# Router logits and bias products placed behind the first unit's maxima in the head of an attention and experts kernel

### Which function is being tuned?

```python
xn = _layernorm(x, axis=-1)
x = x + _L0_attn_ref(xn, ...) + _L0_ffn_ref(xn, ...)
# attention
latent_kv = x @ w_kv_down
kv = latent_kv @ w_kv_up
q = (x @ w_q).reshape(Bx, Tx, N_HEAD, HEAD_SIZE)
att = softmax(where(causal, q k^T * scale, -inf))
y = (att @ v).reshape(Bx, Tx, HD) @ w_out
# experts
logits = xt @ Wg.T
top1 = jnp.argmax(logits, axis=-1)
h = gelu((xhat * s_e + b_e) @ w1 + bb1)
out = h @ w2 + bb2          # kept where top1 == e
```

### What was edited?

On TensorE the logits and the bias products move from in front of the maximum products of unit 0 to behind them, and so do the values of unit 0. They are written into the bank `bl` in place of `st[0][0]`. The first scores wait for the copy of the logits ahead of their second group. On VectorE the first round of maxima stands ahead of the low parts of inputs 2 and 3, the copy of the logits behind the maxima, and the statistics of tiles 0 to 3 behind the choice of the expert.

```diff
-            dve.wait_ge(v_xn, B)
-            statistics(xn, range(0, TT))
             low_queries_of(0, 0)
             low_keys_of(0, 0, bl)
+            maxima(0, 0)
             low_inputs(2)
             low_inputs(3)
+            maxima(0, 1)
+            maxima(0, 2)
+            low_queries_of(1, 1)
             dve.wait_ge(p_logit, 1)
-            nc.vector.tensor_copy(bias_h[:], st[0][0][:, 2 * P:2 * P + G])
-            nc.vector.tensor_copy(logit[:]..., st[0][0][:, P:P + NT * E]).then_inc(v_logit, 1)
-            step(-1, 7, -1, norm=False)
+            nc.vector.tensor_copy(bias_h[:], bl[:, 2 * P:2 * P + G])
+            nc.vector.tensor_copy(logit[:]..., bl[:, P:P + NT * E]).then_inc(v_logit, 1)
+            low_keys_of(1, 1, bq)
             choose()
-            statistics(xn, range(4, 8))
+            dve.wait_ge(v_xn, B)
+            statistics(xn, range(0, 2 * TT))
...
# TensorE, logits(): both groups of products go to bl instead of st[0][0]
-                    mm(st[0][0][:, P + t * E:P + (t + 1) * E], xnT[:, t * P:(t + 1) * P], cols8[:, 0, :],
+                    mm(bl[:, P + t * E:P + (t + 1) * E], xnT[:, t * P:(t + 1) * P], cols8[:, 0, :],
...
# TensorE, scores()
                     if g == 1 and (not isinstance(u, int) or u > 1):
                         pe.wait_ge(v_r, u - 1)
+                    elif g == 1 and u == 0:
+                        pe.wait_ge(v_logit, 1)
...
# TensorE, step()
                 if first:
-                    project_v(kn)
                     columns()
-                    logits()
                     pe.wait_ge(v_fold, 5)
...
                     if first:
-                        pe.wait_ge(v_logit, 1)
                         pe.wait_ge(v_xl, B)
+                        pe.wait_ge(v_cols, 1)
                     else:
                         pe.wait_ge(a_e, 6 * (u + 1))
                     max_round(1 - i, 2)
+                if first:
+                    project_v(kn)
+                    pe.wait_ge(v_k, 1)
+                    logits()
```

More of the change, by code:

```diff
@@ L625, in _ @@
             nc.vector.tensor_copy(cols8[:].rearrange("p a e -> p (a e)"), st[0][0][:, 0:3 * E]).then_inc(v_cols, 1)
-            dve.wait_ge(v_xn, B)
-            statistics(xn, range(0, TT))
             low_queries_of(0, 0)
             low_keys_of(0, 0, bl)
+            maxima(0, 0)
             low_inputs(2)
             low_inputs(3)
+            maxima(0, 1)
+            maxima(0, 2)
+            low_queries_of(1, 1)
             dve.wait_ge(p_logit, 1)
-            nc.vector.tensor_copy(bias_h[:], st[0][0][:, 2 * P:2 * P + G])
-            nc.vector.tensor_copy(logit[:].rearrange("p t e -> p (t e)"), st[0][0][:, P:P + NT * E]).then_inc(v_logit, 1)
-            step(-1, 7, -1, norm=False)
+            nc.vector.tensor_copy(bias_h[:], bl[:, 2 * P:2 * P + G])
+            nc.vector.tensor_copy(logit[:].rearrange("p t e -> p (t e)"), bl[:, P:P + NT * E]).then_inc(v_logit, 1)
+            low_keys_of(1, 1, bq)
             choose()
-            statistics(xn, range(4, 8))
+            dve.wait_ge(v_xn, B)
+            statistics(xn, range(0, 2 * TT))
             for k in range(HEAD):
@@ L740, in logits @@
                 for g in range(G):
-                    c = st[0][0][:, 2 * P + g:2 * P + g + 1]
+                    c = bl[:, 2 * P + g:2 * P + g + 1]
                     mm(c, w1b.rearrange("p e h -> p (e h)")[:, g * P:(g + 1) * P], ones[:, 0:1], start=True, stop=False)
```

### What does the profiler show before the change?

One profiled execution on the slowest core, in us unless ns is written; L12 is line 12 of the kernel. 1 busy time (PEld: TensorE's weight loads), 2 busy tenths in 40 slices (PEclk: granted clock), 3 DMA queues, 4 the chain that ended last, 5 costly groups with the idle time before them and its releaser, 6 DMA issues.

```text
span 412.5 us, 8593 instructions
## 1 busy us (share of the span) xinstructions
PE 388.1 (94%) x2828; PEld 264.1 (64%) x2828; DVE 293.5 (71%) x848; ACT 246.1 (60%) x467; POOL 219.6 (53%) x357
## 2 busy tenths in 40 slices
PE   1988799999999999999999999999999998999996
PEld 0577566666666666666666666666666665744674
DVE  4865696888777777777777777777777776386874
ACT  1714466666666666666666666666666665784771
POOL 4011565666666666666666666666666666641431
PEclk9966899999999999999999999999999999999999
DMA  8200000001000000020000000210000000200011
GB/s 234 55 2 0 0 2 3 0 2 52 26 2 2 2 2 2 0 76 0 0 0 0 0 0 0 85 42 0 0 0 0 0 2 1 82 22 2 16 35 51
DMA packets 11290, 8.23 MB, mean 20 GB/s; under 512 B 1506, under 2 KB 9860, under 8 KB 11268
## 3 DMA queue, kind: packets, MB, share of 16 engines
q1 hardware_dynamic: 11124, 7.88, 6.2%
q10 hardware_dynamic: 144, 0.07, 0.1%
HBM read 4.54 MB, written 1.05 MB: 14 GB/s over the span
## 4 chain that ended last, share of the span: by engine, by line
PE 72%; DVE 14%; issue 6%; ACT 5%; DMA 1%; SPq 0%; DVEq 0%; ACTq 0%
PE by L810 16%; PE st L786 16%; PE bd L796 6%; PE bq L755 5%; ACT PR L403 5%; PE st L818 5%; DVE be L584 5%; PE st L802 5%; DVE bd L584 3%; PE st L817 3%; PE st L939 3%; PE st L945 2%; PE st L940 2%; DVE mx L584 2%; PE st L796 1%
## 5 line engine op out<-in xcount | busy, mean ns | idle before, releaser
L307 POOL TENSOR_SCALAR_AFFINE_SELECT PR<-PR 128x256 f32<-128x256 f32 x128 | 49.4, 410 | 125.5 <-ACT PR L403 125.5
L584 DVE CUSTOM_DVE_ANT_0 bd<-bd,neg_qk 128x512 f32<-128x512 f32 (+2 forms) x96 | 48.5, 533 | 79.0 <-PE be L796 55.6
L403 ACT ACTIVATE PR<-st 128x512 f32<-128x512 f32 (+1 forms) x192 | 87.2, 530 | 21.9 <-PE st L786 21.7
L810 PE MATMUL by<-PR,VS 128*64 128x256 f32 (+3 forms) x512 | 74.5, 433 | 0.0
L311 POOL TENSOR_TENSOR PS<-PR 128x384 f32<-128x384 f32 x64 | 64.2, 1003 | 5.3
L810 PEld LDWEIGHTS by<-PR,VS 128*64 128x64 f32 x512 | 38.4, 137 | 44.2 <-issue 40.0
L584 DVE CUSTOM_DVE_ANT_0 be<-be,neg_qk 128x512 f32<-128x512 f32 (+2 forms) x96 | 50.5, 554 | 0.0
L786 PE MATMUL st<-QH,KH 64*128 64x512 f32 (+3 forms) x256 | 47.4, 366 | 2.9 <-ACT mrow L397 0.7
L317 POOL TENSOR_TENSOR PS<-PS,PR 128x256 f32<-128x256 f32 x64 | 47.0, 735 | 5.0
L397 ACT ACTIVATE mrow<-st 65x512 fp32r<-65x512 f32 x32 | 19.0, 594 | 50.8 <-PE st L802 50.8
L786 PE MATMUL st<-QL,KH 64*128 64x512 f32 (+3 forms) x256 | 42.4, 326 | 0.0
(11 more groups left out here) (232 smaller groups left out, 815.3 us busy)
## 6 DMA issues: line engine op xcount, KB each, us to landing
w_qk<-w_later SPq DMA_DIRECT2D x3, 512.0 KB, 3.1
yT<-in_L_attn_x_dram SPq DMA_DIRECT2D x4, 256.0 KB, 3.8
yT<-in_L_attn_w_kv_up_dram SPq DMA_DIRECT2D x4, 256.0 KB, 6.9
w_v<-w_later SPq DMA_DIRECT2D x3, 256.0 KB, 2.5
yT<-in_L_attn_w_q_dram SPq DMA_DIRECT2D x1, 512.0 KB, 7.2
w_later<-in_L_attn_w_out_dram SPq DMA_DIRECT2D x1, 512.0 KB
PR<-in_L_attn_x_dram SPq DMA_DIRECT2D x2, 256.0 KB, 3.0
VS<-in_L_attn_x_dram SPq DMA_DIRECT2D x2, 256.0 KB, 3.9
```

Of the source, the lines that this page charges most:

```text
L307: nc.gpsimd.affine_select(out=blocks, in_=blocks, compare_op=ALU.is_ge, fill=0.0, base=0, pattern=[[0, 2], [1, P]], channel_multiplier=-1) ...
L403: nc.scalar.activation(PR[i][h][:, c0:c0 + w], st[h][bank_n][:, 0:w], ACT.Exp).then_inc(a_e, 1)
L584: last = nc.vector.tensor_tensor_reduce(out=src[:, c0:c0 + w], in0=src[:, c0:c0 + w], in1=neg_qk[:, 512 - w:512], scale=1.0, scalar=-3.0e3 ...
L810: last = mm(by[h * DH:(h + 1) * DH, P * j:T], VS[s][:, j, i * P + h * DH:i * P + (h + 1) * DH], PR[i][h][:, c0:c0 + w], start=j == 0, stop ...
```

### How long did it take before?

| | before |
|---|---|
| median of 3 runs | 415.78 us (415.49 to 416.39) |
| the profiled execution's own time | 414.25 us |
| span of the profile | 412.5 us |
| TensorE matmul busy | 388.1 us (94%) |
| VectorE busy | 293.5 us (71%) |
| ScalarE busy | 246.1 us (60%) |
| GpSimd busy | 219.6 us (53%) |
| mean granted TensorE clock | 0.979 |
| chain that ended last, by engine | PE 72%, DVE 14%, issue 6%, ACT 5% |

### What happened to the run time?

Slower: a run takes 0.6% more time than it did.

The changed kernel takes 417.19 us (median of 22 runs, 415.39 to 418.94) against 414.28 us before (22 runs, 412.92 to 416.61). The ratio is 1.006, with a 95% interval of 1.0044 to 1.0077: slower by about 2.5 us. The medians differ by 2.9 us. The profiled executions stand further apart, 418.25 us against 414.25 us, with spans of 416.5 and 412.5 us.

What follows compares the result with a forecast made beforehand. TensorE, busy to the end, was taken to bound the kernel, all later work hanging on the turn. The turn 4.3 us later, less about 0.6 us, leaves 3.7 us: 419.5 us, range 414.8 to 421.2 us.

Steps and rivals of the forecast that it cites:

- Router products stay on the path, with the values: Head, TensorE: logits and bias products, values before them, stay on the path between last maximum product and turn of the maxima.
- The clock falls while TensorE waits, half idle, for VectorE between 21 and 25 us: Head, first maxima: likeliest case, granted clock falls there and logits run at half clock; turn 4.3 us later, at 36.3 us.
- The rival that it falls in the middle of the logits: Head, logits: clock falls only partway through them, for a time near 416.5 us; no chance of its own given.
- 32 slow weight loads of 0.25 us, 8 us: Head, logits at half clock: 32 times 0.25 us is 8 us, against 3.74 us for the passes at full clock.
- The 2 us for the bias products: Head, behind the logits: bias products take 2 us at half clock, against 1 to 1.9 us at full clock.
- Logits from 26.3 us on: Head, TensorE: the half-clock logits and bias products were counted from 26.3 us, to end at 36.3 us.
- The first maximum product was put at 21.1 us: Head, TensorE: without the router block in front, this product can start when the keys are copied, near 21.1 us.
- 0.6 us given back: First scores, behind the turn: about 0.6 us comes back because less of them falls in the slow stretch.
- The sum, 3.7 us, on 415.78 us: Whole kernel: turn 4.3 us later, about 0.6 us back, 3.7 us remain to the end: 419.5 us.
- The other side, a turn 1 us earlier at a full clock: Head: clock stays full through the logits, turn near 31 us, 414.8 us; faster by over 0.2% had chance 0.22.
- Values behind the maxima: Head, TensorE: value projection placed between last maximum product and logits; no separate cost was given for it.

### Why the direction was right and the size was off

**Main cause.** The router products used to run while TensorE would have waited for the keys; behind the maxima they leave TensorE without work from 19.4 to 21.7 us and partly empty until 25.8 us. Its granted clock falls to half there, ahead of the logits. Logits and bias products then take 8.71 us in place of 5.42 us and the values 1.45 us on the path, and the turn of the maxima begins at 36.00 us in place of 32.01 us. With products of 512 columns that nobody reads put into the three waits (one for the keys, two for VectorE), and nothing else changed, the clock stayed full through the logits in the trace, logits and bias products took 5.06 us and the turn began at 31.86 us; that kernel took 415.41 us where the changed one took 418.16 us and the one before 414.91 us. With products of 8 columns in the same waits the clock fell and the kernel took 419.77 us.

The Trainium skill, page "TensorE: Matmul & The Clock Gate", section "What's actually happening", says that "the default state is throttled, and activity releases the throttle." The traces agree in part: the granted clock fell to 0.50 behind TensorE's waits and stayed at 1.00 until about 31 us when wide products filled them, but with 8-column products TensorE was busy in every row and the clock still fell to 0.50 near 25.2 us.

**Router products stay on the path, with the values.** Right. The chain that ended last holds the values with 1.58 us and the logits with 6.63 us, and the delay at the turn, 3.99 us, is the same at the last output transfers.

**The clock falls while TensorE waits, half idle, for VectorE between 21 and 25 us.** Right that it falls ahead of the logits, but another wait was first: it fell at about 21.7 us, behind 2.32 us without work until ScalarE's copy of the keys, which the prediction did not count among the causes. The waits for VectorE cost it as well. With the first wait filled by wide products, TensorE was busy for 0.50 to 0.57 us of each us from 22 to 25 us, as foreseen; the clock fell at about 25.0 us and the logits were slow all the same. The rival that it falls in the middle of the logits was seen in no trace: without wide products in all three waits it fell ahead of them each time.

**32 slow weight loads of 0.25 us, 8 us.** Too large, by 1.3 us. The 0.25 us was read from a row of the bias products at half clock, not of the logits. The logits' own loads covered 6.94 us for 32 at half clock, 0.217 us each, and the bias products began 6.68 us after the logits. The 2 us for the bias products held: from the first of them at 33.97 us to the turn at 36.00 us.

**Logits from 26.3 us on.** Too early by 1.0 us: 27.29 us. The first maximum product was put at 21.1 us, but ScalarE's copy of the keys ended at 21.61 us in this execution and the product began at 21.74 us. In the kernel before, about 5 us lay between that copy and the product (21.05 to 26.10 us), so a copy somewhat later would have cost nothing; now it is on the path. The first maximum products and the values ran at half clock besides.

**0.6 us given back.** Not there. From the turn to the return of the clock it was 6.2 us in both traces (32.0 to 38.2 and 36.0 to 42.2), so as much of the first scores ran at half clock as before.

**The sum, 3.7 us, on 415.78 us.** This is the step that failed, by its base above all. The start of the logits was 1.0 us too early, their length 1.3 us too long, and the 0.6 us did not come back, so for the profiled pair the sum was near (4.0 us), in part because the misses cancel. But the delay was worked out from an execution of the kernel before that took 414.25 us, with a mean clock of 0.979, and was added to the median of three other executions, 415.78 us. Over 22 executions that kernel took 414.28 us: 1.5 us of the 2.3 us between 419.5 and 417.19 us. In a second set of 21 executions of it, the 11 with a mean clock of 0.977 or 0.979 took 413.57 to 414.91 us and the 10 with 0.973 or 0.975 took 414.95 to 416.56 us, so by their times the three were of the longer kind.

The other 0.8 us is the delay, 2.9 us between medians (2.5 us by the ratio) in place of 3.7 us. The changed kernel has executions of both kinds too: of the 22, 12 had a mean clock of 0.975 and took 415.93 to 417.45 us, and 9 had 0.971 or less and took 417.58 to 418.94 us, the profiled one among them. By an estimate from these means, 0.975 in place of 0.971 over some 416 us is 3.3 us less at half clock (0.004 x 416 / 0.5). Which stretch is shorter in the executions with 0.975 stays open, since both traces of the changed kernel had 0.971.

The same page of the Trainium skill, in the same section, tells that the count of slow matmuls at a kernel's start differs from run to run. The mean clocks of these executions, 0.969 to 0.979 for one kernel, agree that the time at half clock varies.

**The other side, a turn 1 us earlier at a full clock.** Not reached: with the clock kept full by wide products the turn came 0.15 us earlier than before the change and the kernel was level with the one before (ratio 1.002, interval 0.9996 to 1.0045). In that run the fillers themselves held up the first maximum product, from 20.76 us, when the keys were copied, to 22.11 us, so the order's own worth at a full clock was measured only with that handicap.

**Values behind the maxima.** The prediction had them only in the start of the logits. With the values alone put back in front the kernel took 415.75 us against 418.16 us; in its trace the turn came 2.43 us earlier, about 1.4 us of that by the values off the path and 0.86 us by keys that were copied earlier, with the clock still falling (near 23.5 us) and the logits still slow (6.99 us).

### What carries over to other kernels?

Before work is moved out of a wait of TensorE, look at what the wait leaves behind: the price may be the clock of all that follows, and a block that then runs at half clock is worth keeping where the clock is still full. When a delay is read from one trace and added to a median, see first that the profiled execution is like the median one, in time and in mean granted clock: here it took 414.25 us and the median of three was 415.78 us. A copy with slack in front of it loses that slack when the work that covered it moves away, and its own lateness then counts.

### What did the runs show that was not expected?

Being busy did not keep the clock: with 8-column products in the waits every row from 20 us on had TensorE fully busy, and the granted clock still fell near 25.2 us. The 8-column logits took 0.213 us a pass at half clock and 0.117 us at full (6.83 and 3.74 us for 32), so they slowed by a factor of 1.83. Weight loads overlap each other, so the time of a row over its count is a pace and not the time of one: single loads of the logits lasted 0.19 us at full clock and 0.33 us at half. The passes of the bias products, with one column, came every 0.25 us at half clock (8 in 2.03 us), slower than the logits' every 0.21 us. Equal mean clocks do not mean equal times either: in one comparison, executions at 0.975 took 415.50 to 416.56 us before, and 418.05 and 418.82 us with the narrow products.
